# Second layer up to its substitution: key taps, decays, router steps and row broadcasts in another order

### What does this kernel compute?

```python
mixed = concatenate([q, k, v])                     # 4 + 4 + 8 heads of 128
mixed = silu(causal_dwconv(mixed, conv_w))         # 4 taps along the sequence
g = -exp(A_log) * softplus(a + dt_bias)
def step(S, inp):                                  # one token, scanned
    S = S * exp(gt)[..., None, None]
    kv = einsum('bhk,bhkv->bhv', kt, S)
    delta = (vt - kv) * bt[..., None]
    S = S + einsum('bhk,bhv->bhkv', kt, delta)
    o = einsum('bhk,bhkv->bhv', qt, S)
...
probs = softmax(x @ w_router); topv, topi = top_k(probs, 2)   # the last mixture, 8 experts of 512
```

### What does the change do?

Five edits. The matmuls of the last two key and query heads (`qkv 6`) are listed ahead of the first tile of the mixture, and their taps are split around `prepk 3`. ScalarE's exponentials are listed chunk by chunk instead of two chunks at a time. The router's steps (`rows`, `gpick`) come behind `prepk 3` and the taps. The third and fourth row broadcast are issued only when the first and the second have landed. The matmul of the first value head is listed early; that of the second uses bank 4 instead of bank 5, so that `sub 0`, which clears banks 1 and 5, does not wait for ScalarE's reading of it.

```diff
-QBANK = (2, 3, 4, 5, 2, 3, 2, 5, 4, 5) + (4,) * (HV - 2)
+QBANK = (2, 3, 4, 5, 2, 3, 2, 5) + (4,) * HV
...
-    order += [("gam", 0), ("rise", 2), ("low", 3), ("rise", 3), ("rr", 0), ("xt0",), ("keys", 2), ("keys", 3), ("fh", 0)]
-    order += [("prepk", 0), ("prepk", 1), ("rows",), ("gpick",), ("gelu", 0), ("qkv", 6), ("fh", 1), ("gelu", 1), ("fo", 0), ("taps", 6, (1, 2, 3))]
-    order += [("fh", 2), ("fo", 1), ("fh", 3), ("gam", 1), ("gelu", 2), ("gelu", 3), ("prepk", 2), ("prepk", 3)]
-    made[:] = [4, 3]
+    order += [("gam", 0), ("gam", 1), ("rise", 2), ("low", 3), ("rise", 3), ("rr", 0), ("xt0",), ("keys", 2), ("keys", 3), ("qkv", 6), ("fh", 0)]
+    order += [("prepk", 0), ("prepk", 1), ("gam", 2), ("fh", 1), ("qv_mm", 8), ("prepk", 2), ("taps", 6, (1,)), ("gelu", 0), ("gelu", 1)]
+    order += [("fo", 0), ("fh", 2), ("fo", 1), ("fh", 3), ("gam", 3), ("prepk", 3), ("taps", 6, (2, 3)), ("gelu", 2), ("gelu", 3), ("rows",), ("gpick",)]
+    made[:] = [4, 2]
+    order += ffn_rest()
     def v_and_tiles(m):
 
         tiles = ffn(2)
-        ahead = {8: [("qv", 8), ("qv_mm", 9), ("fo", 2)], 9: [("qv_act", 9)]}.get(m, [("qv", m)])
-        return ahead + tiles[:2] + [("qvb", m), ("vtap", m)] + tiles[2:]
+        return [("qv_act" if m == 8 else "qv", m)] + tiles[:2] + [("qvb", m), ("vtap", m)] + tiles[2:]
...
                 for c in range(NT):
+                    if c >= 2:
+                        sp_.wait_ge(*s[f"d_gr{c - 2}"].at(16))
                     part = bass.AP(tensor=scrg.tensor, offset=c * HV * P, ap=[[0, P], [1, HV * P]])
...
-                    need(*{8: ("v_cv", 3), 9: ("v_cv", 8), 10: ("a_vw", 1)}.get(m, ("a_vw", m - 8)))
+                    need(*{8: ("v_cv", 3)}.get(m, ("a_vw", m - 8)))
...
-                def gam(pair):
-                    if pair == 0:
+                def gam(c):
+                    if c == 0:
...
-                    for i in range(NT * pair, NT * pair + NT):
+                    for i in range(2 * c, 2 * c + 2):
...
                     if i == 0:
                         dve.wait_ge(*s["v_nt"].at(NT))
-                        dve.wait_ge(*s["a_vw"].at(2))
```

### What does the profiler show before the change?

How to read it: one execution, slowest core, us unless ns; L and a number is a source line. 1 busy time by engine, 2 the same in 40 slices (tenths; PEclk the granted TensorE clock), 3 DMA queues, 4 the chain that set the end, 5 groups by cost and what they waited for, 6 DMA issues and landing times.

```text
span 323.3 us, 5350 instructions; the slowest of 8 cores (318.6 to 323.3 us)
## 1 busy us (share of the span) xinstructions
PE 290.7 (90%) x1903; PEld 185.4 (57%) x1903; DVE 222.9 (69%) x728; ACT 150.6 (47%) x280; POOL 110.3 (34%) x101
## 2 busy tenths in 40 slices
PE   6999999985888899965999984999999999999995
PEld 2443436664123554532676652668898998777763
DVE  5589898792468548759749993628998675455853
ACT  1242220110897029769388894532452535435430
POOL 3430045592200020699377884023404040401000
PEclk9999999998599999999799999599999999999999
DMA  7987378594030000623331225000000000102001
GB/s 158 316 316 198 84 172 197 156 268 149 15 124 2 0 3 1 152 108 68 42 95 60 67 65 121 12 0 2 2 0 2 4 2 0 65 2 65 2 1 32
DMA packets 19623, 25.27 MB, mean 78 GB/s; under 512 B 10004, under 2 KB 14060, under 8 KB 19340
## 3 DMA queue, kind: packets, MB, share of 16 engines
q1 hardware_dynamic: 17020, 14.18, 17.4%
q10 hardware_dynamic: 2576, 10.75, 10.7%
HBM read 21.91 MB, written 3.01 MB: 77 GB/s over the span
## 4 chain that ended last, share of the span: by engine, by line
PE 52%; DVE 19%; DMA 10%; issue 7%; POOL 5%; ACT 3%; SPq 1%; POOLq 0%; DVEq 0%; ACTq 0%
PE bank L614 4%; PE bank L540 3%; DVE bank L1851 3%; DVE arena L1849 3%; ACT arena L1111 3%; PE bank L670 3%; DMA scrm<-arena 2%; DMA arena<-scrk 2%; PE bank L601 2%; PE bank L948 2%; DVE arena L1819 2%; PE bank L606 2%; PE bank L938 2%; PE bank L909 2%; PE bank L979 2%
## 5 line engine op out<-in xcount | busy, mean ns | idle before, releaser
L991 PEld LDWEIGHTS bank<-wring,arena 128*128 128x128 f32 x256 | 34.1, 195 | 16.7 <-issue 12.3
L991 PE MATMUL bank<-wring,arena 128*128 128x128 f32 x256 | 34.5, 280 | 1.6 <-DVE arena L1819 1.4
L979 PE MATMUL bank<-arena,wring 128*128 128x512 f32 x64 | 33.5, 604 | 1.7 <-DVE arena L1819 1.3
L1339 POOL TENSOR_TENSOR arena<-arena 128x512 f32<-128x512 f32 x16 | 20.3, 1274 | 33.2 <-DMA arena<-scrw 24.8
L1273 ACT ACTIVATE arena<-bank,w_small 128x512 f32<-128x512 f32 x32 | 22.0, 690 | 20.6 <-PE bank L979 20.3
L1381 POOL TENSOR_TENSOR arena<-arena 128x511 f32<-128x511 f32 (+2 forms) x24 | 27.5, 1146 | 11.6 <-ACT arena L1184 10.3
L1610 DVE CUSTOM_DVE_ANT_0 junk<-bank,arena 128x384 f32<-128x384 f32 (+2 forms) x64 | 27.4, 486 | 5.4 <-PE bank L632 5.4
L1111 ACT ACTIVATE arena<-bank 128x512 f32<-128x512 f32 (+1 forms) x48 | 21.1, 538 | 16.5 <-PE bank L656 16.4
L1097 ACT ACTIVATE arena<-bank 128x512 f32<-128x512 f32 x17 | 10.2, 598 | 33.1 <-PE bank L601 28.4
L1184 ACT ACTIVATE arena<-bank,w_small 128x512 f32<-128x512 f32 x32 | 20.3, 691 | 4.7 <-PE bank L778 2.6
L1626 DVE TENSOR_TENSOR arena<-arena 128x256 f32<-128x256 f32 (+1 forms) x24 | 12.1, 514 | 15.0 <-ACT arena L1111 14.7
(11 more groups left out here) (309 smaller groups left out, 597.0 us busy)
## 6 DMA issues: line engine op xcount, KB each, us to landing
arena<-scrw SPq DMA_DIRECT2D x32, 128.0 KB, 3.9
wring<-in_w_last ACTq DMA_DIRECT2D x6, 512.0 KB, 3.3
arena<-scrg SPq DMA_DIRECT2D x4, 512.0 KB, 8.3
w_Wqkvz<-in_Wqkvz ACTq DMA_DIRECT2D x1, 1536.0 KB
arena<-in_gu ACTq DMA_DIRECT2D x1, 1152.0 KB, 11.1
wring<-in_w_last SPq DMA_DIRECT2D x2, 512.0 KB, 3.8
arena<-in_attn ACTq DMA_DIRECT2D x1, 848.0 KB, 13.1
arena<-scrq SPq DMA_DIRECT2D x4, 192.0 KB, 5.2
```

The lines of the kernel that those rows point to most:

```text
L979: mm(bank[HBANK[f]][:, :], wring[:, e % 2, k * P:(k + 1) * P], xn1T, start=True, stop=True).then_inc(*s["p_fh"].up)
L991: last = mm(bank[o][:, t * P:(t + 1) * P], GH[:, f % 2, t * P:(t + 1) * P], wring[:, e % 2, FC * P + k * D:FC * P + (k + 1) * D], start=(f ...
```

### How fast was the old version?

| | us |
|---|---|
| median of 3 runs (lowest, highest) | 339.52 (327.79, 352.17) |
| profiled execution | 325.11 |
| span of its slowest core | 323.3 |
| busy TensorE, matmul | 290.7 (90%) |
| busy VectorE | 222.9 (69%) |
| busy ScalarE | 150.6 (47%) |
| busy GpSimd | 110.3 (34%) |

### Did it help?

The kernel now needs 3.2% less time.

| | before | after |
|---|---|---|
| median (lowest, highest) of 4 executions, us | 333.94 (327.79, 352.17) | 320.81 (317.28, 325.15) |
| ratio after to before, 95% interval | | 0.9682 [0.9623, 0.9742] |
| profiled execution, us | 325.11 | 325.15 |
| spans of its 8 cores, us | 318.6 to 323.3 | 311.5 to 323.4 |

The kernel became 3.2% faster, by an interval of 2.6 to 3.8%. Executions of one kernel differ by several per cent with the clock that its cores are granted, so the ratio compares the two fast executions of each kernel (327.79 and 328.35 with 317.28 and 318.00 us), and what follows is read core by core and counted from z, the start of the first normalization of the second layer, without the cores whose z comes later than 118 us. The profiled execution of before, 325.11 us, is not among the four timed ones and is quicker than each of them.

The account below looks back on a forecast made before the run. It took VectorE's chain to the substitution and TensorE's tile chain as the bounds: 3.7 us saved at the substitution and likely 1 us from broadcasts, about 4.5 us off 325 to 328, gave 322 us, range 315 to 334.

Parts of the forecast that it names:

- VectorE's chain up to the substitution ends last: Before the substitution, of three chains side by side VectorE's ends last, its last key products done at 157.97 us.
- The predicted end of the last products: On VectorE, the last chunk's key products were to end at 152.7 us, 5.3 us earlier.
- 3.7 us would remain: At the substitution's start: with taps, router and small steps still following on VectorE, about 163.2 us, 3.7 us saved.
- 1 us more from the broadcasts: At GpSimd's wait for the first row broadcast: earlier landing saves up to 2.45 us, likely one.
- The router's steps, put down at the 4.90 us: On VectorE, after the last key products: router steps were counted at 4.90 us ahead of the substitution.
- VectorE's small steps and the blocks' return: Ahead of the substitution: blocks back near 161.5 us, VectorE's small steps done at about 163.2 us.
- TensorE's wait of 4.23 us goes and the tile chain moves as far: On TensorE, before the first value head: the 4.23 us wait for taps vanishes and the tile chain moves equally.
- both chains need to move: Up to the substitution: a gain needs both VectorE's chain and TensorE's tile chain to move, and both do.
- behind the substitution nothing changes: From the substitution onward: the steps were to keep their times, adding no gain or loss.
- the likeliest case: Whole kernel: a time within 2% of before, chance 0.62; faster by over 2% had 0.30, slower 0.08.
- the 4.5 predicted: Whole kernel: about 4.5 us off a time of 325 to 328 us, giving 322 us.

### Why was the prediction right in direction and too small?

The main cause of the gain: the key products of the third and fourth chunk no longer stand behind the router's steps and the last keys' taps on VectorE, so the substitution, which waits for them through scratch, starts 5.3 us earlier (45.3 instead of 50.6 us after the layer's first normalization, means of 8 cores). Moving the router's two steps alone in the kernel before brought 4.8 us of it; the other edits without that move brought 3.4, so the two overlap: the products wait for their decays once either is out of the way. The second cause was not foreseen: TensorE's clock, worth 3.0 us on the four cores that kept it and 1.8 us in the mean of eight.

- That VectorE's chain up to the substitution ends last, and that taking router and taps out of its way is what counts: right. The predicted end of the last products, 5.3 us earlier, was measured as 6.0.
- That 3.7 us would remain, as taps, router and small steps still follow before the substitution, and 1 us more from the broadcasts: the size was off. On the core of the forecast, core 7, the substitution started at 160.96 us, not 163.2. The router's steps, put down at the 4.90 us of the profile before, took 2.9 us there: a 128x8 copy in them fell from 0.92 to 0.17 us, and two one-column operations from 0.93 and 1.18 to 0.16 us. The products themselves ended 1.2 us ahead of the estimate. So VectorE's small steps and the blocks' return, put 1.7 us apart, came together: on five cores VectorE was the later one, on three the blocks, by 0.15 to 0.61 us, 0.51 on core 7.
- That the broadcasts in two goes save about 1 us: not borne out. With all four issued at once in the changed kernel the substitution started at the same 45.3 us. In two goes they land sooner (5.7 us, against 8.3 before and 7.4 with all four at once), but GpSimd is busy with its masks until 19.4 us after the normalization anyway.
- That TensorE's wait of 4.23 us goes and the tile chain moves as far: wrong. The end of the mixture's tiles on TensorE moved by 1.1 us, from 76.2 to 75.1 us after the normalization. TensorE's waits from 15 us after the normalization to that end were 6.3 us before and 5.8 us after, in the mean of eight cores. It now waits 1.77 to 3.32 us for ScalarE's first gelus, on five cores 1.27 us more for a later one. And the router's steps, now behind, give their weights later: TensorE waits 0.94 to 3.02 us for them, 2.08 on core 4, with the second value head's matmul behind them in its order. The Trainium skill, "TensorE: Matmul & The Clock Gate", section "Step-by-step: what each phase is for", says that matmuls stay in program order and only weight loads are pulled ahead; the trace agrees, as the head's matmul ran at 157.12 us on core 4, right behind the transposes that had waited until 156.68. Nor did both chains need to move: with these transposes put behind the value head, the tiles ended 3.4 us earlier still, and the layer took 201.6 us from its first normalization to the end, against 200.4 and 201.3 in two traces of the changed kernel.
- That behind the substitution nothing changes: this is the step that failed most. Before, the mixture's tiles ended first, TensorE stood while the substituted blocks were copied, stored and fetched, its granted clock fell to between 0.55 and 0.77 there, and the steps behind, which join the substituted blocks, ran at the lower level (eight 128x128 matmuls in 2.08 us). After, the substitution ends first and the tiles fill this trip: 1.16 us for the same matmuls, and 88.5 us instead of 91.5 to 95.9 from the first joining step to the next normalization on the four cores that held 1.00. In the kernel before, seven matmuls on constants put into that idle time gave 88.5 or 88.6 us on all eight cores. With the router's steps moved alone, the substitution came as early, but the tiles ended at 72.5 us, and the clock fell to between 0.50 and 0.87.

So the time came to 320.81 us, within 315 to 334 and near the 322 predicted, while the likeliest case had been less than 2% and the ratio is 0.9682. The nearness is in part luck: 320.81 is the median of two executions at 317.28 and 318.00 us and two at 323.62 and 325.15, and from 328.07 us, the mean of the two of before, to 317.64 the fall is 10.4 us, over twice the 4.5 predicted. Of what the sum lacked, the traces show 0.8 us at the substitution's start and the clock's 1.8 to 3.0 us. In the mean of eight cores they account for 6.4 us from the normalization to the end. The kernel before was traced in an execution of 325.11 us, against which 317.64 is 7.5 us less; the four executions behind the ratio left no traces, and where the rest lies stays open.

### What carries over to other kernels?

Order an in-order engine's steps by what waits furthest behind them: here a softmax and a top-2 whose results were wanted much later stood ahead of products on which a DMA round trip and 26 us of substitution hung. When one chain moves, ask what now lies in the gaps of the others: work that ends late can be worth more than work that ends early, if it keeps TensorE busy across a round trip. Removing a wait that is not on the path can gain nothing: with the transposes put off, the tiles ended 3.4 us earlier, the clock fell on all four cores read, and the layer became no shorter. So look at the granted clock behind every gap that a new order opens.

### What did the runs show of the hardware?

The clock's price stands out clearly: over eight traces, 23 cores whose granted clock was 1.00 between 85 and 100 us after the layer's first normalization took 88.5 or 88.6 us from the first joining step to the next normalization, in four orders of steps, while those that fell took 90.0 to 97.3 us. The two levels are seen in one instruction group, 1.16 us at 2.4 GHz and 2.08 us at 1.2 GHz. Whether a core keeps its clock was decided narrowly: in the changed kernel's first trace the cores whose tiles ended 75.5 us or more after the normalization held 1.00, and those that ended at 74.9 us or before fell to between 0.50 and 0.93. The one at 0.50 ended its tiles at 74.5 us, later than two that kept 0.85 and 0.93, so this time alone does not tell how deep a core falls.

A 128x8 copy on VectorE took 0.92 us in the kernel before and 0.17 us in the changed kernel, on all eight cores. Core 7, before and after:

```profile
146.75 0.92 DVE L1470 COPY top<-top 128x8 f32<-128x8 f32 x1
```

```profile
155.18 0.17 DVE L1472 COPY top<-top 128x8 f32<-128x8 f32 x1
```

Before, GpSimd was in the middle of a rise, an operation on 128x512, when the copy began, and on every core the copy ended 0.03 us behind that operation. After, no GpSimd operation was running when it began. An experiment that changes only this was not made, so that the copy waits for GpSimd is what the eight cores of each trace suggest, and no more.
